# A decoder layer: VectorE instead of GpSimd makes the low halves of the gated results

## The chip, the core and the metric

The kernel runs as one program on one core of a Trainium2 chip. The metric is the device time of one execution in microseconds; a comparison gives the median of several runs. The core has five engines with queues of their own, each of which works strictly in order: TensorE (PE; its weight loads are shown apart as PEld), VectorE (DVE), ScalarE (ACT), GpSimd (POOL) and SyncE (SP, which only issues transfers here). They wait for one another on semaphores.

## The reference

A post-norm decoder layer: x is 16 sequences of 56 tokens, 512 wide, float32. Three parts follow one another: a state-space mixer (128 heads of 64 in 8 groups), a cross attention to 1500 keys per sequence, and a feed-forward part with routed low-rank additions. The change lies in the mixer:

```
h    = rmsnorm(x) * norm_w
proj = h @ in_proj_w.T                      # gate, hid, B, C, dt
hBC  = silu(causal_conv(proj[hid,B,C], taps=4))
y    = diagonal part of the scan + Dp * hid  # one chunk of 56 tokens, so no carried state
yg   = y * silu(gate)
ygr  = yg * rsqrt(mean over the 1024 channels of a group(yg^2) + eps)
out  = x + (ygr * gnorm_w) @ out_proj_w.T
```

## The kernel before

The mixer's products are made in float32 quality from two rounded halves: an operand a is kept as a high half (rounded by a copy to fp32r, made by ScalarE) and a low half (a minus the high half), and a product is high·high + high·low + low·high, three TensorE matmuls. For the input weights the halves are `w_hi`, `w_lo`, for the output weights `wo_hi`, `wo_lo`, for the gated result `y_hi`, `y_lo`.

The mixer runs over 8 groups g of 8 chunks; a chunk c is 128 channels (two heads) by 896 tokens. A group is written out as 8 steps st, and every engine has its own list of calls for a step. The lists are software-pipelined by hand:

- TensorE: `project` (L1113) of the hidden channels of chunk st into `proj[0]`, `transpose_hid` (L1143) of chunk st-1, `project` of the gate channels of chunk st into `proj[1]`, then `y_product` (L1156) of chunk st-1. In step 0 there are two more projections in front (B and C) and `cb_product` (L1168). After step 1 comes `second_half(g)`, after step 5 `first_half(g)`: output passes of 7 token tiles by 12 matmuls (L1181) over four chunks, the chunks 4 to 7 of the group before and the chunks 0 to 3 of this one. An output pass starts when `y_low` and `wo_low` of its first three chunks are there, and its tenth matmul (c=3) also waits for the fourth chunk's. A `project` into `proj[0]` first waits (`conv_tap`) until VectorE's taps have read the last content of that bank.
- VectorE: `add_skip` (L794, two instructions) and `multiply_gate` (L807) of chunk st-2, which make `yg`; `weigh` (L847) and `scale_hid` (L825, two) of chunk st-1; `taps` (L780, three) of chunk st; `wo_low` (L814) of chunk st-2; `differences` (L837) of chunk st+3. After step 1 it adds the output pass into `part` and `acc` (`add_output`, L875 and L878), in front of which `group_squares` (L860 to L865) finishes the group's mean square, of which GpSimd takes the power (L426).
- ScalarE: `distance`, in steps 1 and 5 the exponentials of four chunks (L615), `y_high` (L582) and `squares` (L589/L593) of chunk st-2, `split_high` (L521), `wo_high` (L600), `first_tap` (L555) of chunk st from the bank, `split_high`, `silu` and `silu_gate` (L567), and after step 5 the copies of the output pass (L666).
- GpSimd: `y_low` (L414) of chunk st-2, `split_low` (L398), `add_squares` (L421) of chunk st-2, `split_low`.

`yg` and `gate` have two buffers, `y_hi`, `y_lo`, `wo_hi`, `wo_lo` four. `add_skip` of a chunk waits for `y_low` of the chunk two before it, whose `yg` buffer it writes. After the last group, steps 0 and 1 run once more for the last two chunks (`live` is false), and the last `second_half` follows; then VectorE starts on the keys of the attention (`keys_part`, L886).

Of the kernel before, what the change touches and what calls it, by code (L numbers as in the profile page):

```python
# [15 lines left out]
f32 = mybir.dt.float32  # L16
f32r = mybir.dt.float32r
ALU = mybir.AluOpType
# [12 lines left out]
CT = 8  # L31
# [25 lines left out]
def layer_kernel(nc, A):  # L57
    ctx = ExitStack()
    with ctx:
        def sb(name, shape, dt=f32, stack=ctx):  # L60
            return stack.enter_context(nc.sbuf_tensor(name, shape, dt))
# [4 lines left out]
        def sem(name):  # L66
            return ctx.enter_context(nc.semaphore(name))
# [33 lines left out]
        yg = sb("yg", [P, 2, TOK], f32, mix)  # L101
# [9 lines left out]
        y_hi = sb("y_hi", [P, 4, TOK], f32r, mix)  # L111
        y_lo = sb("y_lo", [P, 4, TOK], f32r, mix)
# [76 lines left out]
        s = {n: sem(n) for n in names}  # L189
# [8 lines left out]
        def wait(eng, semaphore, per, g, k):  # L198

            if isinstance(g, int):  # L200
                if per * g + k > 0:
                    eng.wait_ge(semaphore, per * g + k)
            else:
                eng.wait_ge(semaphore, g * per + k)

        def within(g, c):

            return not isinstance(g, int) or 0 <= g * CT + c < GROUPS * CT

        def has_group(g):  # L210
            return not isinstance(g, int) or g < GROUPS
# [4 lines left out]
        def seqs(ap):  # L216

            return ap.rearrange("p (b i) -> p b i", b=SEQS)

        def bank_seqs(t):  # L220

            return t.rearrange("p h (b i) -> p (h b) i", i=PAD)[:, :, 0:LEN]
# [144 lines left out]
        def _(pool):  # L367
            g_ = nc.gpsimd
# [23 lines left out]
            def split_low(g, idx):  # L392
                if not w_exists(g, idx):
                    return
                wait(pool, s["w_high"], WT, g, idx + 1)
                wait(pool, s["w_used"], WT, g, idx - 2)
                slot = idx % 3
                g_.tensor_tensor(w_lo[:, slot, :], w_raw[:, slot, :], w_hi[:, slot, :].bitcast(f32),  # L398
                                 ALU.subtract).then_inc(s["w_low"], 1)
# [7 lines left out]
            pool.wait_ge(s["residual_loaded"], 16)  # L407
            g_.tensor_tensor(acc[:], acc[:], acc[:], ALU.add).then_inc(s["residual_set"], 1)

            def y_low(g, c):  # L410
                if not within(g, c):
                    return
                wait(pool, s["y_high"], CT, g, c + 1)
                g_.tensor_tensor(y_lo[:, c % 4, :], yg[:, c % 2, :], y_hi[:, c % 4, :].bitcast(f32),  # L414
                                 ALU.subtract).then_inc(s["y_low"], 1)

            def add_squares(g, c):
                if not within(g, c) or c % CT == 0:
                    return
                wait(pool, s["sq_done"], CT, g, c + 1)  # L420
                g_.tensor_tensor(out=sqsum[:], in0=sq[:], in1=sqsum[:], op=ALU.add).then_inc(s["sqsum_done"], 1)  # L421

            def group_rms(g):

                wait(pool, s["ms_done"], 1, g, 0)
                g_.tensor_tensor(rg[:], ms[:], epsc[:], ALU.pow).then_inc(s["rg_done"], 1)  # L426

            def group(g, steps=CT):
                for st in range(steps):
                    if st == 0:  # L430
                        split_low(g, 2)
                    y_low(g, st - 2)
                    if st == 0:
                        split_low(g, 3)
                    split_low(g, 4 + 2 * st)
                    add_squares(g, st - 2)
                    split_low(g, 5 + 2 * st)
                    if st == 1 and not (isinstance(g, int) and g == 0):
                        group_rms(g)
            over_groups(pool, group)  # L440
            group(GROUPS, 2)


# [289 lines left out]
        def _(dve):  # L733
            v = nc.vector
# [37 lines left out]
            def taps(g, idx, col, m):  # L772

                dst, src = seqs(conv[:, m % 2, :]), bank_seqs(proj[idx % 2])
                for sh in range(1, TAPS):
                    if sh == 1:
                        wait(dve, s["tap0_done"], 10, g, m + 1)
                    else:
                        wait(dve, s["conv_tap"], 30, g, 3 * m + sh - 1)
                    v.scalar_tensor_tensor(out=dst[:, :, sh:LEN], in0=src[:, :, 0:LEN - sh],  # L780
                                           scalar=conv_w[:, bass.ds(col, 1), TAPS - 1 - sh],
                                           in1=dst[:, :, sh:LEN], op0=ALU.mult,
                                           op1=ALU.add).then_inc(s["conv_tap"], 1)
# [17 lines left out]
            def multiply_gate(g, c):  # L801

                if not within(g, c):
                    return
                wait(dve, s["gate_done"], CT, g, c + 1)
                wait(dve, s["yres_done"], CT, g, c + 1)
                v.tensor_tensor(yg[:, c % 2, :], yg[:, c % 2, :], gate[:, c % 2, :],  # L807
                                ALU.mult).then_inc(s["p_done"], 1)

            def wo_low(g, c):  # L810
                if not within(g, c):
                    return
                wait(dve, s["wo_high"], CT, g, c + 1)
                v.scalar_tensor_tensor(out=wo_lo[:, c % 4, :], in0=wo_raw[:, c % 2, :],  # L814
                                       scalar=gnorm[:, bass.ds(g * CT + c, 1)],
                                       in1=wo_hi[:, c % 4, :].bitcast(f32), op0=ALU.mult,
                                       op1=ALU.subtract).then_inc(s["wo_low"], 1)
# [22 lines left out]
            def weigh(g, c):  # L840

                if not within(g, c):
                    return
                wait(dve, s["exp_done"], CT, g, c + 1)
                wait(dve, s["y_done"], CT, g, c)
                wait(dve, s["cbm_done"], 1, g, 1 if c >= 0 else 0)
                v.scalar_tensor_tensor(  # L847
                    out=mixw[:], in0=decay[:, c % 4, :].rearrange("p (h q i) -> p h q i", h=2, i=LEN), scalar=1.0,
                    in1=bc(cbm[:], 1, 2), op0=ALU.mult, op1=ALU.mult).then_inc(s["m_done"], 1)
# [56 lines left out]
            def group(g, steps=CT):  # L906
                live = has_group(g)
                first = isinstance(g, int) and g == 0
                for st in range(steps):
                    add_skip(g, st - 2)  # L910
                    if live:
                        multiply_gate(g, st - 2)
                    weigh(g, st - 1)
                    if not live:
                        scale_hid(g, st - 1)
                        multiply_gate(g, st - 2)
                        if st == 0:
                            wo_low(g, -2)
                            wo_low(g, -1)
                    if live and st == 0:  # L920
                        taps(g, 0, g + GROUPS * CT, 0)
                        taps(g, 1, g + GROUPS * CT + GROUPS, 1)
                    if live:
                        scale_hid(g, st - 1)
                        taps(g, 2 + 2 * st, g * CT + st, 2 + st)
                        wo_low(g, st - 2)
                    if first and st == 0:
                        dve.wait_ge(s["cst_evac"], 4)
                        for c in range(3):
                            differences(0, c)  # L930
                    differences(g, st + 3)
                    if not live and st == 1:
                        v.memset(bank[:, 3, 0:KJ * SQ].rearrange("p (j i) -> p j i", i=SQ)[:, :, KP - 3 * SQ:SQ],
                                 LOWEST).then_inc(s["lowest_set"], 1)
                        dve.wait_ge(s["p_done"], GROUPS * CT)
                        keys_part(0, 0, 0)
                        keys_part(0, 0, 1)
                    if st == 1 and not first:
                        group_squares(g)
                        for t in range(TT):  # L940
                            add_output(g, t)
                            if not live:
                                norm1_stats(t)
                    if live and st == 0:
                        mask_cb(g)
            over_groups(dve, group)
            group(GROUPS, 2)


# [473 lines left out]
```

## Time and profile before

| | |
|---|---|
| median of 3 runs | 1488.67 us (1488.58 to 1489.81) |
| the profiled execution | 1492.33 us, its span 1490.6 us |
| PE busy | 1424.6 us (96%) |
| DVE busy | 996.9 us (67%) |
| ACT busy | 751.9 us (50%) |
| POOL busy | 501.6 us (34%) |
| granted TensorE clock, mean | 0.981 of full speed |

Busy time is summed over the instructions of an engine; the span is what the profile covers of the execution, 1.7 us less than its time. The eight groups of the mixer fill about 20 to 1190 us of the span and repeat every 144.55 us; steps 2 to 5 of one of them lie between 357.7 and 405.2 us. The attention takes the rest.

### The profile page before, as it was taken

How to read it: one execution, taken by the hardware profiler on the slowest of the kernel's cores; microseconds unless marked ns; L12 is line 12 of the kernel's file. 1: busy time of each engine (PE TensorE's matmuls, PEld its weight loads, DVE VectorE, ACT ScalarE, POOL GpSimd, SP SyncE). 2: the span in 40 equal slices, each digit the busy share in tenths (PEclk: the TensorE clock that was granted, in tenths of full speed). 3: DMA queues.
4: the chain of work that ended last, by engine and by line, in shares of the span. 5: the costliest groups of instructions: out<-in, count | busy, mean ns of one | idle time of the engine just before them, and what ended most of it. 6: DMA issues, size and time to landing. Idle time of an engine off the chain costs nothing.

```text
span 1490.6 us, 29598 instructions
## 1 busy us (share of the span) xinstructions
PE 1424.6 (96%) x12540; PEld 1164.9 (78%) x12540; DVE 996.9 (67%) x1312; ACT 751.9 (50%) x1003; POOL 501.6 (34%) x368
## 2 busy tenths in 40 slices
PE   5899999999999999999999999999999779999895
PEld 4798989898889888888988898989898554445452
DVE  5774768476847675676577566747683776888764
ACT  5764636563746364636554564455455344533340
POOL 5252435242534243433343343425243320112001
PEclk9999999999999999999999999999999889999997
DMA  4431213121312131222122221222130455566600
GB/s 149 121 104 53 80 56 99 54 89 42 97 58 86 46 102 54 73 58 89 55 72 65 83 72 54 84 64 86 40 97 23 184 202 207 207 255 259 178 19 13
DMA packets 53345, 142.57 MB, mean 96 GB/s; under 512 B 9777, under 2 KB 9905, under 8 KB 46951
## 3 DMA queue, kind: packets, MB, share of 16 engines
q1 hardware_dynamic: 51518, 137.01, 27.9%
q0 software_dynamic: 1696, 3.67, 0.8%
q8 instruction: 99, 1.62, 0.5%
q14 instruction: 32, 0.26, 0.1%
HBM read 136.53 MB, written 2.29 MB: 93 GB/s over the span
## 4 chain that ended last, share of the span: by engine, by line
PE 85%; issue 7%; DVE 4%; DMA 2%; ACT 1%; POOL 1%; POOLq 0%; ACTq 0%; DVEq 0%
PE bank L1113 46%; PE bank L1181 21%; PE bank L1156 5%; PE bank L1143 4%; PE bank L1336 3%; PE bank L1285 2%; PE bank L1309 2%; DMA x1p<-acc 1%; DVE conv L780 1%; PE bank L1305 1%; PE bank L1168 1%; PE bank L1324 0%; DVE part L741 0%; DMA part<-in_x 0%; PE bank L1192 0%
## 5 line engine op out<-in xcount | busy, mean ns | idle before, releaser
L1113 PE MATMUL bank<-h_hi,w_hi 128*128 128x448 f32 x1152 | 338.1, 375 | 2.2 <-DVE conv L780 2.2
L414 POOL TENSOR_TENSOR y_lo<-yg,y_hi 128x896 fp32r<-128x896 f32 x64 | 136.2, 2127 | 581.5 <-ACT y_hi L582 541.4
L1113 PE MATMUL bank<-h_lo,w_hi 128*128 128x448 f32 x1152 | 328.0, 366 | 0.0
L1113 PE MATMUL bank<-h_hi,w_lo 128*128 128x448 f32 x1152 | 327.2, 365 | 0.0
L780 DVE SCALAR_TENSOR_TENSOR conv<-bank,conv_w,conv 128x880 f32<-128x880 f32 (+2 forms) x240 | 267.9, 1117 | 85.2 <-ACT conv L555 79.4
L1113 PEld LDWEIGHTS bank<-h_hi,w_lo 128*128 128x128 f32 x1152 | 216.8, 188 | 17.4
L1113 PEld LDWEIGHTS bank<-h_lo,w_hi 128*128 128x128 f32 x1152 | 216.9, 188 | 17.1
L398 POOL TENSOR_TENSOR w_lo<-w_raw,w_hi 128x512 fp32r<-128x512 f32 x144 | 188.3, 1308 | 119.0 <-ACT w_hi L521 117.5
L1113 PEld LDWEIGHTS bank<-h_hi,w_hi 128*128 128x128 f32 x1152 | 208.2, 188 | 20.0 <-DVE conv L780 2.6
L825 DVE TENSOR_TENSOR hd_dt<-bank,dt_j 128x512 f32<-128x512 f32 x128 | 82.3, 685 | 209.0 <-PE bank L1143 209.0
L1181 PE MATMUL bank<-wo_hi,y_hi 128*128 128x512 f32 x448 | 178.6, 399 | 7.9 <-POOL y_lo L414 3.8
L1181 PE MATMUL bank<-wo_lo,y_hi 128*128 128x512 f32 x448 | 176.5, 394 | 0.0
L1181 PE MATMUL bank<-wo_hi,y_lo 128*128 128x512 f32 x448 | 176.0, 393 | 0.0
L582 ACT ACTIVATE y_hi<-yg 128x896 fp32r<-128x896 f32 x64 | 60.9, 951 | 205.0 <-DVE yg L807 204.7
L562 ACT ACTIVATE hid<-conv 128x896 f32<-128x896 f32 x64 | 61.0, 953 | 150.4 <-DVE conv L780 150.2
L421 POOL TENSOR_TENSOR sqsum<-sq,sqsum 128x896 f32<-128x896 f32 x56 | 119.8, 2140 | 0.0
L1181 PEld LDWEIGHTS bank<-wo_hi,y_hi 128*128 128x128 f32 x448 | 85.1, 190 | 29.9 <-issue 6.2
L555 ACT ACTIVATE conv<-bank,conv_b,conv_w 128x896 f32<-128x896 f32 x80 | 87.0, 1088 | 31.7 <-PE bank L1113 31.6
L1285 PE MATMUL bank<-keysT,qT 32*64 32x384 f32 (+1 forms) x2048 | 88.0, 485 | 13.2 <-DVE keysT L886 9.6
L1181 PEld LDWEIGHTS bank<-wo_hi,y_lo 128*128 128x128 f32 x448 | 85.2, 190 | 18.3
L1181 PEld LDWEIGHTS bank<-wo_lo,y_hi 128*128 128x128 f32 x448 | 85.3, 190 | 17.1
L1285 PEld LDWEIGHTS bank<-keysT,qT 32*64 32x64 f32 x2048 | 52.0, 133 | 49.7 <-issue 33.0
(161 smaller groups left out, 1884.7 us busy)
## 6 DMA issues: line engine op xcount, KB each, us to landing
w_raw<-in_w_in SPq DMA_DIRECT2D x144, 256.0 KB, 2.9
decay<-cs_scratch SPq DMA_DIRECT2D x128, 196.0 KB
ring_a<-in_context SPq DMA_DIRECT2D x24, 1024.0 KB, 8.6
ring_b<-in_context SPq DMA_DIRECT2D x21, 1024.0 KB
wo_raw<-in_w_out SPq DMA_DIRECT2D x64, 256.0 KB, 2.7
ring_b<-in_context SPq DMA_DIRECT2D x3, 896.0 KB
acc<-in_x SPq DMA_DIRECT2D x1, 1792.0 KB, 9.2
out<-z POOLq DMA_DIRECT2D x16, 112.0 KB, 3.4
```

The lines of the kernel that those rows point to most:

```text
L398: g_.tensor_tensor(w_lo[:, slot, :], w_raw[:, slot, :], w_hi[:, slot, :].bitcast(f32), ALU.subtract).then_inc(s["w_low"], 1)
L414: g_.tensor_tensor(y_lo[:, c % 4, :], yg[:, c % 2, :], y_hi[:, c % 4, :].bitcast(f32), ALU.subtract).then_inc(s["y_low"], 1)
L421: g_.tensor_tensor(out=sqsum[:], in0=sq[:], in1=sqsum[:], op=ALU.add).then_inc(s["sqsum_done"], 1)
L555: a(seqs(conv[:, m % 2, :]), bank_seqs(proj[idx % 2]), ACT.Identity, bias=conv_b[:, bass.ds(col, 1)], scale=conv_w[:, bass.ds(col, 1), TAP ...
L562: a(real(dst), seqs(conv[:, m % 2, :]), ACT.Silu).then_inc(s["silu_done"], 1)
L582: a(y_hi[:, c % 4, :], yg[:, c % 2, :], ACT.Copy).then_inc(s["y_high"], 1)
L780: v.scalar_tensor_tensor(out=dst[:, :, sh:LEN], in0=src[:, :, 0:LEN - sh], scalar=conv_w[:, bass.ds(col, 1), TAPS - 1 - sh], in1=dst[:, :, ...
L825: v.tensor_tensor(hd_dt[:, 4 * r:4 * r + 4, :].rearrange("p q (h d) -> p q h d", h=2), yt[:, r, :].rearrange("p (q h d) -> p q h d", q=4, ...
L1113: last = mm(place, w[:, k * P:(k + 1) * P], x[:, k, half * HALF:(half + 1) * HALF], start=(k == 0 and i == 0), stop=(k == KT - 1 and i == 2))
L1156: last = mm(yt[HD * h:HD * (h + 1), b, pair * PAD:pair * PAD + LEN], hd_dt[own_rows, pair, HD * h:HD * (h + 1)], mixw[own_rows, h, pair, : ...
L1181: last = mm(ob[:, b, :], y[:, c, tok], w[:, c, :], start=(c == 0 and i == 0), stop=(c == 3 and i == 2))
L1285: last = mm(scores[PAD * q:PAD * (q + 1), row, :].rearrange("p (j i) -> p j i", i=SQ)[:, :, 0:n], qT[lo:lo + SQ, b // 4, b % 4, PAD * q:PA ...
```

## The change

VectorE gets the instruction that GpSimd had, with the same operands and the same wait for `y_high`: in a live step between `taps` and `wo_low`, in the two last steps behind `multiply_gate`.

```diff
 GpSimd, per step:
                     if st == 0:
                         split_low(g, 2)
-                    y_low(g, st - 2)
                     if st == 0:
                         split_low(g, 3)
 VectorE:
+            def y_low(g, c):
+                if not within(g, c):
+                    return
+                wait(dve, s["y_high"], CT, g, c + 1)
+                v.tensor_tensor(y_lo[:, c % 4, :], yg[:, c % 2, :], y_hi[:, c % 4, :].bitcast(f32),
+                                ALU.subtract).then_inc(s["y_low"], 1)
...
                     if not live:
                         scale_hid(g, st - 1)
                         multiply_gate(g, st - 2)
+                        y_low(g, st - 2)
                         if st == 0:
                             wo_low(g, -2)
                             wo_low(g, -1)
...
                     if live:
                         scale_hid(g, st - 1)
                         taps(g, 2 + 2 * st, g * CT + st, 2 + st)
+                        y_low(g, st - 2)
                         wo_low(g, st - 2)
```

## Rows read from the trace of the kernel before

**Rows 1.** The page: the chain that ended last, shares by engine
```profile
PE 85%; issue 7%; DVE 4%; DMA 2%; ACT 1%; POOL 1%; POOLq 0%; ACTq 0%; DVEq 0%
```

**Rows 2.** The page's costliest groups: busy, mean ns of one | idle before, releaser
```profile
L1113 PE MATMUL bank<-h_hi,w_hi 128*128 128x448 f32 x1152 | 338.1, 375 | 2.2 <-DVE conv L780 2.2
L414 POOL TENSOR_TENSOR y_lo<-yg,y_hi 128x896 fp32r<-128x896 f32 x64 | 136.2, 2127 | 581.5 <-ACT y_hi L582 541.4
...
L1113 PEld LDWEIGHTS bank<-h_hi,w_lo 128*128 128x128 f32 x1152 | 216.8, 188 | 17.4
```

**Rows 3.** Waits, whole span: who waited for whom: us in total, times, longest
```profile
DVE hd_dt L825 <- PE bank L1143: 209.0, 55, 20.2
...
PE bank L1181 <- POOL y_lo L414: 3.8, 1, 3.8
```

**Rows 4.** The chain in order of time (start, us, what), 20 to 420 us
```profile
104.21 5.06 PE bank L1113 x24
...
369.54 5.06 PE bank L1113 x24
...
381.42 5.06 PE bank L1113 x24
...
393.30 5.06 PE bank L1113 x24
...
405.18 14.96 PE bank L1181 x65
```

**Rows 5.** VectorE in order of time, 312 to 372 us: start, us, line, operation [idle before]
```profile
341.58 0.69 DVE L875 TENSOR_TENSOR part<-bank,part 128x512 f32<-128x512 f32 x1 [1.94 <-PE bank L1181]
...
359.29 1.27 DVE L794 SCALAR_TENSOR_TENSOR yg<-hid,skip,bank 128x448 f32<-128x448 f32 x2
...
365.74 3.42 DVE L780 SCALAR_TENSOR_TENSOR conv<-bank,conv_w,conv 128x880 f32<-128x880 f32 x3 [1.25 <-ACT conv L555]
```

**Rows 6.** VectorE in order of time, 372 to 412 us
```profile
377.18 3.42 DVE L780 SCALAR_TENSOR_TENSOR conv<-bank,conv_w,conv 128x880 f32<-128x880 f32 x3 [0.82 <-ACT conv L555]
380.52 0.99 DVE L814 SCALAR_TENSOR_TENSOR wo_lo<-wo_raw,gnorm,wo_hi 128x512 fp32r<-128x512 f32 x1
...
382.43 1.26 DVE L794 SCALAR_TENSOR_TENSOR yg<-hid,skip,bank 128x448 f32<-128x448 f32 x2
383.79 1.09 DVE L807 TENSOR_TENSOR yg<-yg,gate 128x896 f32<-128x896 f32 x1
...
388.87 3.42 DVE L780 SCALAR_TENSOR_TENSOR conv<-bank,conv_w,conv 128x880 f32<-128x880 f32 x3 [0.63 <-ACT conv L555]
...
394.14 1.26 DVE L794 SCALAR_TENSOR_TENSOR yg<-hid,skip,bank 128x448 f32<-128x448 f32 x2
...
402.14 3.42 DVE L780 SCALAR_TENSOR_TENSOR conv<-bank,conv_w,conv 128x880 f32<-128x880 f32 x3 [2.02 <-ACT conv L555]
405.48 0.74 DVE L814 SCALAR_TENSOR_TENSOR wo_lo<-wo_raw,gnorm,wo_hi 128x512 fp32r<-128x512 f32 x1
```

**Rows 7.** ScalarE in order of time, 372 to 412 us
```profile
384.92 0.96 ACT L582 ACTIVATE y_hi<-yg 128x896 fp32r<-128x896 f32 x1 [1.42 <-DVE yg L807]
...
387.75 1.08 ACT L555 ACTIVATE conv<-bank,conv_b,conv_w 128x896 f32<-128x896 f32 x1
```

**Rows 8.** GpSimd in order of time, 372 to 412 us
```profile
379.67 1.28 POOL L398 TENSOR_TENSOR w_lo<-w_raw,w_hi 128x512 fp32r<-128x512 f32 x1
```

**Rows 9.** VectorE in order of time, 43 to 130 us (group 0, its step 5)
```profile
104.28 1.27 DVE L794 SCALAR_TENSOR_TENSOR yg<-hid,skip,bank 128x448 f32<-128x448 f32 x2
```

**Rows 10.** VectorE in order of time at the mixer's end, 1126 to 1215 us
```profile
1176.91 4.56 DVE L814 SCALAR_TENSOR_TENSOR wo_lo<-wo_raw,gnorm,wo_hi 128x512 fp32r<-128x512 f32 x2 [1.63 <-ACT wo_hi L600]
...
1183.89 4.62 DVE L886 STREAM_TRANSPOSE keysT<-ring_a 128x1024 f32<-128x1024 f32 x4
1190.14 0.39 DVE L860 TENSOR_TENSOR picked<-bank,own 128x224 f32<-128x224 f32 x1 [1.63 <-PE bank L1192]
```

**Rows 11.** GpSimd in order of time, the same stretch
```profile
1176.34 2.08 POOL L414 TENSOR_TENSOR y_lo<-yg,y_hi 128x896 fp32r<-128x896 f32 x1 [9.66 <-ACT y_hi L582]
```

More of the change, by code:

```diff
@@ L408, in _ @@
             g_.tensor_tensor(acc[:], acc[:], acc[:], ALU.add).then_inc(s["residual_set"], 1)
[L410 to L415, printed above, removed]
             def add_squares(g, c):
```

## The prediction

> **What bounds the kernel now.** I read the chain that ended last, then the costliest groups, then the waits, and last each engine's instructions in order of time in one group. 85% of the chain is TensorE [rows 1], and the largest product group, 1152 matmuls with 338.1 us, had only 2.2 us of idle time in front of it [rows 2]: in the mixer TensorE runs through, and its bubbles are all somebody else could give back. GpSimd stands idle for 581.5 us in front of its 64 `y_low` (136.2 us of work) [rows 2]; it is not late. VectorE waits 209.0 us for TensorE's transposes, in 55 waits, the longest 20.2 us [rows 3]. So by the averages the change moves work from an engine with slack to another with slack. The order in time tells more. TensorE needs 11.88 us for a step (369.54, 381.42, 393.30, 405.18) [rows 4]. VectorE and ScalarE run a loop beside it. Let D be the start of `add_skip` and S that of the taps of a step. From D, VectorE makes the skip and the gate (its gate begins at 383.79 and takes 1.09), ScalarE goes on at 384.92 with `y_high`, squares and two copies and ends the first tap at 387.75 + 1.08 = 388.83, and the taps start at 388.87 [rows 6, 7]. That is S - D = 6.44 us (388.87 - 382.43), and none of it waits for TensorE. From S, taps, `wo_low` and `differences` lead to the next D: 394.14 - 388.87 = 5.27 us [rows 6]. The loop takes 11.71 us, 0.17 less than TensorE's step. VectorE's idle times inside it (0.63 us in front of the taps at 388.87) are waits for the loop's own ScalarE part, so new work there is not absorbed by them. This is the resource that the change loads.
>
> **The new instruction.** The trace has no `y_low` on VectorE. The nearest row is the gate product: same operation class, 128x896, both inputs and the output in SBUF, 1.09 us [rows 6]. Three taps recorded as 3.42 us are followed after 3.34 us (377.18 to 380.52) [rows 6], so an instruction delays the next by 0.08 less than its record: 1.01 us. Below, `wo_low` shows that the fp32r output costs nothing extra (0.74 us for 512 elements). Bounds: 0.74 us, the same kind of output with 512 elements, and 1.09 + 1.28 = 2.37, if it had to sit out a whole `split_low` of GpSimd [rows 8]. I take 1.01.
>
> **What it gives back.** `wo_low` takes 0.74 us at 405.48 and 0.99 at 380.52, where GpSimd's `split_low` (379.67 + 1.28 = 380.95) overlaps it [rows 6, 8]. At the mixer's end two of them take 4.56 us beside GpSimd's `y_low` that began at 1176.34 [rows 10, 11]. GpSimd loses 2.13 us of work in front of each `split_low`, so that one ends earlier (in these steps about 9.4 us after D by ScalarE's copies, while `y_low` starts at D + 6.44 + 3.34 = 9.78), and I take 0.25 back in steps 3 and 4. Bounds: nothing, or 0.25.
>
> The Trainium skill says in "SBUF — State Buffer", section "SBUF: two separate sides", that VectorE with two SBUF inputs and GpSimd share a port pair, and that the pair is "an exclusive lock, not a bandwidth split", held for the whole instruction. The trace agrees in its two places: at 1176.91 the first `wo_lo` had to sit out the rest of a 2.08 us instruction [rows 10, 11]. The rule speaks against this change, because `y_low` becomes one more VectorE instruction that can be shut out, or can shut GpSimd out; by the placing above it finds the port free with 0.4 us to spare, so here the rule changes no term, and it is the third rival below.
>
> **The sum in a group.** Step 2 starts afresh behind the output pass: D = 359.29, S = 365.74 [rows 5]. From there:
> - next D (step 3) was 377.18 - 6.44 = 370.74; it is 1.01 later, 371.75. S = 378.19, the taps end at 381.61. The next projection, due at 381.42, must wait for them. With about 0.2 for the hand-over and a weight load (188 ns [rows 2]) it is 0.39 late.
> - D (step 4) = 378.19 + 5.27 + 1.01 - 0.25 = 384.22, 1.79 later than 382.43. S = 390.66, taps end 394.08, with the hand-over 394.28 against 393.30: TensorE is 0.98 late.
> - D (step 5) = 390.66 + 6.03 = 396.69. Here ScalarE also makes exponentials, and S - D = 402.14 - 394.14 = 8.00: S = 404.69. `wo_low`, now behind `y_low`, ends at 404.69 + 3.34 + 1.01 + 0.74 = 409.78, with the hand-over 409.98. The output pass, due at 405.18, starts at 406.16, and its tenth matmul, nine of some 0.23 us later (14.96 us for 65 [rows 4]), at 408.23: it waits 1.75 us.
> - The pass ends 0.98 + 1.75 = 2.73 us late. In other words VectorE falls back by 1.01 + 0.76 + 0.76 + 1.01 = 3.54 us over four steps, and 0.8 of it were spare.
>
> Behind the pass VectorE has long caught up. In steps 6, 7 and 0 it falls back again, but it starts with D long over: the next D is 1.01 later, then 2 us at most, against slack of 1 us and more at the taps; step 0, with two more projections, makes it up. In step 1 `group_squares` comes some 1.9 us later; the first `add_output` had waited 1.94 us for TensorE [rows 5], and TensorE needs it only a tile later. I count nothing, with 0.3 us per group as the bound. Groups 1 to 7 lose 2.73 each, 19.1. In group 0 step 5 begins with D only 0.07 behind the projection (104.28 to 104.21), not 0.84 (394.14 to 393.30) [rows 4, 6, 9], and VectorE had waited for TensorE in front: about 1 us more is spare, and I take 1.7. That makes 20.8.
>
> **The end of the mixer.** Now the last `y_low` costs 1.09 and not 2.08, and the two `wo_low` (4.56 us) are no longer shut out by a GpSimd `y_low`; TensorE's own wait for it was 3.8 us [rows 3, 10]. The last gate comes about 2 us earlier. But the key transposes stand between `y_low` and `group_squares`: moved up to about 1183.7, their 4.62 us end at 1188.3, and the squares start there and not at 1190.14 [rows 10]. The gain is 1.8 us. Nothing else changes: SyncE's loads of w wait for `split_low`, which only comes sooner; its load of the output weight waits for `wo_low` of an earlier chunk, a step before; `add_skip`'s wait for `y_low` is now met by queue order; and `y_low`'s wait for `y_high` is met in live steps, because ScalarE makes `y_high` before the first tap that the taps waited for. In the two last steps VectorE waits about 1 us for it, inside the sum above.
>
> Total: 20.8 - 1.8 = +19.0 us. The profiled execution (1492.33) would take 1511.3; it stands 3.7 above the median of the runs. On the median it is 1488.7 + 19.0 = 1507.7 us.
>
> **The rivals.**
> 1. The averages are right (chance 0.07): VectorE's 209 us of waiting [rows 3] take up 64 times 1.01, and only the end counts: 1488.7 - 1.8 = 1486.9 us, not slower. It needs a loop below 11.88 us, so `y_low` for 0.17 us or less, or a ScalarE part that starts before the gate product; against it, `y_high` at 384.92 starts right behind the gate's end [rows 6, 7]. At 1486.9 it lies within 0.2% (3 us), which is what a measurement of this kernel can tell from none.
> 2. Only the output pass is hit (0.12): the projections find their bank in time because the loop has more play than I see, and the pass loses some 1.5 us each: 8 x 1.5 - 1.8 = +10, 1499 us.
> 3. `y_low` collides with GpSimd (0.11): if `split_low` or `add_squares` lies later than I place them, it loses up to 1.3 us. For half of that in each of four steps, 2.6 us per group come on top: 8 x 2.6 = 21 more, 1529 us. For it: such overlaps occur in the trace (380.52); against it: GpSimd has one instruction fewer.
> 4. The forecast (0.70). Without the 0.25 given back twice it is 8 x 0.5 = 4 more, with the 0.3 at the second pass 2 more; with 0.1 us less for the instruction 0.4 x 8 = 3 less, with hand-overs at 0.1 another 2.5 less. Its own range is 1502 to 1514.
>
> The range reaches down to the second rival and not up to the third's middle: 1499 to 1515. Slower by over 0.2%: 0.92; within 0.2%: 0.06; faster: 0.02.
>
> **What would show it.** In the changed kernel's trace: `y_lo` on VectorE, 64 times near 1.09 us; `wo_lo` of steps 3 and 4 back at 0.74; TensorE's waits for the taps (L780) up from 2.2 us to about 0.98 x 7, near 7 us; its waits for `wo_lo` in the first output pass near 1.5 to 1.75 us, eight times; a group's period 147.3 and not 144.55 us; the last `picked` 1.8 us closer to the last gate's group. The prediction is wrong if the period stays at 144.55, if TensorE waits in other places (a low half of w, the second pass), or if the waits drop the granted clock in the mixer, which would cost far more than they do.

## The result, and the profile after

| | before | changed |
|---|---|---|
| median | 1488.62 us (4 runs) | 1507.21 us (4 runs, 1506.30 to 1508.77) |
| ratio, 95% interval | | 1.0128 [1.0115, 1.0140] |
| profiled execution, its span | 1492.33, 1490.6 us | 1508.77, 1507.0 us |
| DVE / POOL busy | 996.9 / 501.6 us | 1050.7 / 367.0 us |

The change makes the kernel 18.6 us slower (1.3%); forecast were 19.0 us and 1507.7 us. The page of the changed kernel, in the form of [rows 1] and [rows 2] (shares of the chain; then line, engine, operation, out<-in, count | busy, mean ns | idle before, releaser):

```profile
PE 65%; DVE 13%; issue 12%; ACT 7%; DMA 2%; POOL 1%; ACTq 0%; DVEq 0%; POOLq 0%
...
L1115 PE MATMUL bank<-h_hi,w_hi 128*128 128x448 f32 x1152 | 338.6, 375 | 6.1 <-DVE conv L772 6.1
...
L1183 PE MATMUL bank<-wo_hi,y_hi 128*128 128x512 f32 x448 | 179.3, 400 | 18.3 <-DVE wo_lo L814 15.0
```

TensorE's share of the chain fell from 85% to 65%, and VectorE and ScalarE stand in it with 13% and 7%. A chain that goes through three engines in turn, in a kernel whose TensorE is busy for 95% of the span, fits a loop beside the bound engine that has become the longer one; e1 to e3 test that. The matmuls themselves take as long as before (338.6 against 338.1 us); what is new stands in the idle time in front of them: 6.1 us for the taps (before 2.2) and 15.0 us for `wo_low`, of which 2.7 lie in the last output pass. One of the eight waits of the first output passes, in TensorE's order of time:

```profile
413.62 0.39 PE L1183 MATMUL bank<-wo_hi,y_lo 128*128 128x512 f32 x1
415.44 0.47 PE L1183 MATMUL bank<-wo_hi,y_hi 128*128 128x512 f32 x1 [1.43 <-DVE wo_lo L814]
```

From here on the length of such a wait is the spacing of the two starts less the usual 0.23 us: here 1.82 - 0.23 = 1.6 us. The idle time in the brackets is some 0.2 us less, because a matmul's record is longer than the spacing.

VectorE in order of time in the changed kernel, steps 2 to 5 of the group of [rows 5] and [rows 6] (start, us, line, operation [idle before <-releaser]):

```profile
364.79 1.27 DVE L786 SCALAR_TENSOR_TENSOR yg<-hid,skip,bank 128x448 f32<-128x448 f32 x2
...
371.23 3.42 DVE L772 SCALAR_TENSOR_TENSOR conv<-bank,conv_w,conv 128x880 f32<-128x880 f32 x3 [1.25 <-ACT conv L547]
374.57 1.08 DVE L807 TENSOR_TENSOR y_lo<-yg,y_hi 128x896 fp32r<-128x896 f32 x1
375.57 0.74 DVE L814 SCALAR_TENSOR_TENSOR wo_lo<-wo_raw,gnorm,wo_hi 128x512 fp32r<-128x512 f32 x1
...
377.24 1.26 DVE L786 SCALAR_TENSOR_TENSOR yg<-hid,skip,bank 128x448 f32<-128x448 f32 x2
...
383.69 3.42 DVE L772 SCALAR_TENSOR_TENSOR conv<-bank,conv_w,conv 128x880 f32<-128x880 f32 x3 [1.78 <-ACT conv L547]
...
388.02 0.75 DVE L814 SCALAR_TENSOR_TENSOR wo_lo<-wo_raw,gnorm,wo_hi 128x512 fp32r<-128x512 f32 x1
...
389.69 1.26 DVE L786 SCALAR_TENSOR_TENSOR yg<-hid,skip,bank 128x448 f32<-128x448 f32 x2
...
396.13 3.43 DVE L772 SCALAR_TENSOR_TENSOR conv<-bank,conv_w,conv 128x880 f32<-128x880 f32 x3 [1.78 <-ACT conv L547]
...
402.14 1.27 DVE L786 SCALAR_TENSOR_TENSOR yg<-hid,skip,bank 128x448 f32<-128x448 f32 x2
...
410.15 3.42 DVE L772 SCALAR_TENSOR_TENSOR conv<-bank,conv_w,conv 128x880 f32<-128x880 f32 x3 [2.35 <-ACT conv L547]
413.50 1.14 DVE L807 TENSOR_TENSOR y_lo<-yg,y_hi 128x896 fp32r<-128x896 f32 x1
414.56 0.74 DVE L814 SCALAR_TENSOR_TENSOR wo_lo<-wo_raw,gnorm,wo_hi 128x512 fp32r<-128x512 f32 x1
```

VectorE still has idle time in front of every set of taps: in step 2 as much as before (1.25 us), in the three other steps more (1.78 for 0.63 in step 4). It is not slack: VectorE there waits for ScalarE, which had waited for VectorE's gate product.

### The profile page after: what moved, and what is told of

It reads as the page before. It is cut to its first block, busy times and chain, and to the rows that moved or that the text cites. A ratio compares the mean times of both kernels' runs of the same rounds, so it can differ in the third digit from the quotient of the medians.

```text
span 1507.0 us, 29598 instructions
## 1 busy us (share of the span) xinstructions
PE 1428.2 (95%) x12540; PEld 1164.5 (77%) x12540; DVE 1050.7 (70%) x1376; ACT 753.8 (50%) x1003; POOL 367.0 (24%) x304
## 3 DMA queue, kind: packets, MB, share of 16 engines
q8 instruction: 99, 1.62, 0.5%
## 4 chain that ended last, share of the span: by engine, by line
PE 65%; DVE 13%; issue 12%; ACT 7%; DMA 2%; POOL 1%; ACTq 0%; DVEq 0%; POOLq 0%
PE bank L1115 34%; PE bank L1183 19%; DVE conv L772 4%; PE bank L1158 3%; PE bank L1145 2%; PE bank L1338 2%; DMA x1p<-acc 2%; ACT conv L547 2%; DVE y_lo L807 2%; ACT sq L585 1%; PE bank L1311 1%; DVE decay L837 1%; DVE wo_lo L814 1%; ACT wo_hi L592 1%; DVE keysT L886 1%
## 5 line engine op out<-in xcount | busy, mean ns | idle before, releaser
L1115 PE MATMUL bank<-h_hi,w_hi 128*128 128x448 f32 x1152 | 338.6, 375 | 6.1 <-DVE conv L772 6.1
L513 ACT ACTIVATE w_hi<-w_raw 128x512 fp32r<-128x512 f32 x144 | 88.0, 617 | 0.0
```

Of the source, the lines that this page charges most:

```text
L513: a(w_hi[:, idx % 3, :], w_raw[:, idx % 3, :], ACT.Copy).then_inc(s["w_high"], 1)
L1115: last = mm(place, w[:, k * P:(k + 1) * P], x[:, k, half * HALF:(half + 1) * HALF], start=(k == 0 and i == 0), stop=(k == KT - 1 and i == 2))
```

## The experiments

Nine runs were made; e7 is the changed kernel once more and e8 is e4 once more. They came in three sets: e1 to e4, then e5 to e8, then e9. The kernel before had a median of 1488.47 us in each of the first two and of 1486.95 in the last, and each ratio is against the one of its own set.

| kernel | median | ratio, 95% interval |
|---|---|---|
| e1, all low halves in front of `scale_hid` | 1486.07 | 0.9982 [0.9970, 0.9993] |
| e2, only step 5 there | 1497.97 | 1.0063 [1.0045, 1.0081] |
| e3, all but step 5 there | 1487.55 | 0.9988 [0.9975, 1.0000] |
| e4, GpSimd makes them too | 1517.00 | 1.0198 [1.0174, 1.0223] |
| e6, VectorE makes half the columns | 1493.95 | 1.0037 [1.0023, 1.0050] |
| e7, changed kernel again | 1507.57 | 1.0129 [1.0110, 1.0149] |
| e8, e4 again | 1515.64 | 1.0185 [1.0168, 1.0202] |
| e5, e1 with later key transposes | 1483.22 | 0.9967 [0.9955, 0.9978] |
| e9, a longer wait at the pass | 1523.39 | 1.0238 [1.0220, 1.0257] |

**Is it the work or its place?** e1, e2 and e3 are one edit with different sets of steps, for e1 all eight, for e2 `(5,)`, for e3 all but 5:

```diff
                     weigh(g, st - 1)
+                    if live and st in (0, 1, 2, 3, 4, 5, 6, 7):
+                        y_low(g, st - 2)
...
                         taps(g, 2 + 2 * st, g * CT + st, 2 + st)
-                        y_low(g, st - 2)
+                        if st not in (0, 1, 2, 3, 4, 5, 6, 7):
+                            y_low(g, st - 2)
```

> Against the changed kernel, VectorE makes the same 64 low halves, but in live steps before scale_hid, right behind weigh, instead of between the taps and wo_low. Loop theory (the loss is the place: behind the taps the instruction lengthens the VectorE-ScalarE loop from 11.71 us to 12.4 and more, and in front of scale_hid it lies beside ScalarE's copies, where VectorE waited anyway): the whole loss goes, the group's period is 144.55 us again, TensorE's waits for the taps are back near 2 us and those for wo_lo near 0 to 4; the end of the mixer stays 1.8 us earlier than in the kernel before: 1486.9 us. Rival (the loss is the amount of work on VectorE, 64 x 1.09 us more): no change against the changed kernel, near 1507 us. Rival (contention with GpSimd on the way): somewhere between, with wo_lo or y_lo above 1.09 us.

Measured: 1486.07 us, 2.4 less than the kernel before and 21 less than the changed one, with the same 64 instructions on VectorE. In the chain of e1 two second output passes of neighbouring groups lie 144.54 us apart (start, us, what):

```profile
192.46 19.31 PE bank L1186 x84
...
337.00 19.31 PE bank L1186 x84
```

VectorE in order of time in e1 shows where the instruction went:

```profile
383.02 1.08 DVE L847 SCALAR_TENSOR_TENSOR mixw<-decay,cbm 128x896 f32<-128x896 f32 x1
384.13 1.09 DVE L807 TENSOR_TENSOR y_lo<-yg,y_hi 128x896 fp32r<-128x896 f32 x1
385.40 1.29 DVE L825 TENSOR_TENSOR hd_dt<-bank,dt_j 128x512 f32<-128x512 f32 x2 [0.19 <-PE bank L1148]
387.09 3.43 DVE L772 SCALAR_TENSOR_TENSOR conv<-bank,conv_w,conv 128x880 f32<-128x880 f32 x3 [0.39 <-ACT conv L547]
```

It fills the stretch in which ScalarE works off its copies; `hd_dt` still waits 0.19 us for TensorE behind it. So the place makes the whole loss, and the amount of work on VectorE is out as its cause. Of the 2.4 us that e1 gains on the kernel before, 1.8 were expected from the end of the mixer, where its trace and that of the changed kernel alike are 1.9 us ahead.

> As the changed kernel, but in step 5 alone the low half is made before scale_hid. Loop theory: steps 2 to 4 still fall back, TensorE is 0.98 us late at the output pass, and wo_low of step 5 ends 1.01 us sooner, so the wait at the tenth matmul falls from 1.75 to 0.74 us: 1.72 us per group in groups 1 to 7, 0.7 in group 0, less 1.8 at the end: +10.9, 1499.5 us. Rival (only the last step in front of the pass counts, all loss is that wo_low comes behind y_low): 1487 us. Rival (amount of work): 1507 us.

Measured: 1497.97 us, +9.5 for +10.9 expected. In e2's chain the group's period is 146.28 us (339.54 - 193.26), 1.73 more than before, where 1.72 was expected:

```profile
193.26 19.31 PE bank L1186 x84
339.54 19.31 PE bank L1186 x84
```

> The mirror of that: in step 5 the low half stays between the taps and wo_low, in all other live steps it is made before scale_hid. Loop theory: VectorE enters step 5 on time, wo_low ends 1.01 us later than before and is 0 to 0.2 us late for the tenth matmul: 1486.9 to 1488.3 us. So of the 1.75 us that a group waits at the output pass hardly any is owed to step 5 alone: the losses do not add up, they are what is left when 3.5 us of lateness meet 0.8 us of slack. Rival (only the last step counts): 1507 us. If the terms simply added, 1487 + (1507 - 1499.5) = 1494.5 us.

Measured: 1487.55 us; TensorE waits in none of the passes of groups 0 to 7, and the period is 144.55 (336.94 - 192.39). So moving step 5 alone back saves 9.2 us (1507.2 to 1498.0), and with the other steps moved back already, the late step 5 costs 1.5 us by the medians (1487.55 and 1486.07) and nothing by the period. The parts don't add up, because the slack in front of the output pass takes up one late instruction of 1.0 us but not four.

```profile
192.39 19.30 PE bank L1186 x84
...
336.94 19.31 PE bank L1186 x84
```

**How much slack?** e6 gives VectorE the columns 0 to 447 and GpSimd the rest, so that nothing is left out:

```diff
 GpSimd, at its old place in live steps:
+                wait(pool, s["y_high"], CT, g, c + 1)
+                g_.tensor_tensor(y_lo[:, c % 4, HALF:TOK], yg[:, c % 2, HALF:TOK],
+                                 y_hi[:, c % 4, HALF:TOK].bitcast(f32), ALU.subtract).then_inc(s["y_low_first"], 1)
...
 VectorE's y_low:
+                if has_group(g):
+                    wait(dve, s["y_low_first"], CT, g, c + 1)
-                v.tensor_tensor(y_lo[:, c % 4, :], yg[:, c % 2, :], y_hi[:, c % 4, :].bitcast(f32),
+                n = HALF if has_group(g) else TOK
+                v.tensor_tensor(y_lo[:, c % 4, 0:n], yg[:, c % 2, 0:n], y_hi[:, c % 4, 0:n].bitcast(f32),
                                 ALU.subtract).then_inc(s["y_low"], 1)
```

> As the changed kernel, but in live steps VectorE makes only the columns 0 to 447 of each low half between the taps and wo_low, and GpSimd makes the columns 448 to 895 at its old place. A VectorE instruction of 448 columns takes 0.62 us and delays the next by 0.54. Loop theory with its slack: VectorE falls back by 4 x 0.54 - 2 x 0.25 = 1.66 us up to the output pass, 0.83 of it is spare, TensorE loses 0.83 us per group in groups 1 to 7 and nothing in group 0, and the projections don't wait: 7 x 0.83 - 1.8 = +4.0, 1492.6 us against 1488.6. Rival (each us of VectorE work costs the same, so half the work costs half): +9.3, 1498 us.

Measured: 1493.95 us, +5.5, between the two but nearer to the loop with slack (+4.0) than to proportion (+9.3). The trace is clearer: the period is 145.46 us (337.89 - 192.43), 0.91 more than before (expected 0.83), and the first pass of group 0 hardly waits:

```profile
192.43 19.31 PE bank L1195 x84
337.89 19.31 PE bank L1195 x84
```

**What is GpSimd's relief worth?** e4 has the same GpSimd instruction as e6, but with all columns, and VectorE makes all columns again.

> As the changed kernel, but in live steps GpSimd makes the low half as well, at its old place, and VectorE then makes it again between the taps and wo_low (the same values; it also waits for GpSimd's, which is done long before). So VectorE's work and place are those of the changed kernel and only GpSimd's relief is gone. If the 0.25 us that I took back in steps 3 and 4 is real (GpSimd's split_low shuts VectorE's instruction out of a shared port for its last quarter of a microsecond), y_lo in those steps takes about 1.33 us and not 1.08, and a group loses 0.5 us more: 8 x 0.5 = 4, 1511 us. Rival (GpSimd doesn't matter): 1507 us. If GpSimd's later split_low holds up TensorE as well: above 1515 us.

Measured: 1517.00 us, 6 more than expected and beyond the 1515 at which a later `split_low` was to hold up TensorE. That rival is out all the same: in e4's trace TensorE waits nowhere for a `w_lo`. The part of the port that VectorE and GpSimd share is as expected in kind: in steps 3 and 4 of e4 `y_lo` takes 1.39 and 1.38 us, where `w_lo` of GpSimd lies over its start, and `wo_lo` is free. VectorE, then GpSimd:

```profile
385.86 1.39 DVE L818 TENSOR_TENSOR y_lo<-yg,y_hi 128x896 fp32r<-128x896 f32 x1
387.18 0.74 DVE L825 SCALAR_TENSOR_TENSOR wo_lo<-wo_raw,gnorm,wo_hi 128x512 fp32r<-128x512 f32 x1
...
398.63 1.38 DVE L818 TENSOR_TENSOR y_lo<-yg,y_hi 128x896 fp32r<-128x896 f32 x1
```

```profile
385.01 1.30 POOL L398 TENSOR_TENSOR w_lo<-w_raw,w_hi 128x512 fp32r<-128x512 f32 x1
...
397.79 1.27 POOL L398 TENSOR_TENSOR w_lo<-w_raw,w_hi 128x512 fp32r<-128x512 f32 x1
```

That is 0.3 us a step in two steps, and e4's period was 0.6 us longer than the changed kernel's. It explains 5 us of the 9.8 between the medians. For the rest both ran again on one chip:

> The changed kernel itself once more, beside the next one, to size the price of GpSimd's relief on one chip: 1507 us. Group period 147.3 us.

> The kernel in which GpSimd makes the low halves too and VectorE again. Its groups took 0.65 us longer than the changed kernel's in the trace (147.95 against 147.30), 4.7 us in all; its median was 9.8 us longer. If the port alone is at work, the difference on one chip is 4 to 5.5 us, 1512 us, and the other 4 to 5 us were the attention's, whose length differs by up to 6 us from run to run with its stretches at half clock. If it comes out at 9 to 10 us again, something besides the groups has become slower.

Measured: 1507.57 and 1515.64 us, 8.1 us apart: more than the port's 5 us again. In e8's trace 3 us lie in two of the eight first passes. TensorE stands still for 2.07 us in front of the tenth matmul of the pass at 262.7, and then works at half clock. Two stretches of e8 (us, busy time of each engine, granted clock, DMA share, GB/s):

```profile
core 0: us, PE busy (x) PEld busy (x) DVE busy (x) ACT busy (x) POOL busy (x), PEclk, DMA share, GB/s
267.50:270.90 3.40, 3.40 (x10) 2.65 (x9) 3.30 (x5) 1.15 (x2) 0.00 (x0) 0.51 0.26 77
262.00:286.00 24.00, 22.09 (x138) 17.94 (x129) 8.97 (x10) 8.50 (x13) 2.71 (x2) 0.93 0.16 51
```

**Does a longer wait bring the clock down?** e9 lengthens the wait and nothing else:

```diff
                         y_low(g, st - 2)
-                        wo_low(g, st - 2)
+                        if st != 5:
+                            wo_low(g, st - 2)
...
                     differences(g, st + 3)
+                    if live and st == 5:
+                        wo_low(g, st - 2)
```

> As the changed kernel, but in step 5 wo_low is issued behind differences and not in front of it, so that the wait at the tenth matmul of each first output pass grows from about 1.8 to about 2.8 us; the loop's length stays. In the kernel that makes the low halves twice, two of eight waits of about 2.3 us were followed by 3.4 us at the lower granted clock, in which the matmuls came 0.43 instead of 0.23 us apart (1.8 us lost each); behind the changed kernel's waits no such stretch is in its trace. If the length of the wait decides, nearly all eight passes now show it: 8 x (1.0 + 1.8) = 22 more, 1529 us. If the two stretches were chance: 8 x 1.0 = 8 more, 1515 us.

Measured: 1523.39 us, 16.2 more than the changed kernel's 1507.21 (17.8 more, if each is taken against the kernel before of its own set), for 22 and 8 expected. Seven of the eight waits grew, to 2.6 to 2.8 us; in group 7 there are no `differences` left for `wo_low` to stand behind. Six of the seven were followed by a stretch at the lower clock; in the two traces of the changed kernel, with eight waits of 1.6 to 1.8 us each, none was. TensorE in order of time in e9 (the wait, and both spacings):

```profile
417.39 0.39 PE L1186 MATMUL bank<-wo_hi,y_lo 128*128 128x512 f32 x1
420.23 0.73 PE L1186 MATMUL bank<-wo_hi,y_hi 128*128 128x512 f32 x1 [2.45 <-DVE wo_lo L814]
...
422.46 0.63 PE L1186 MATMUL bank<-wo_hi,y_lo 128*128 128x512 f32 x1
422.88 0.63 PE L1186 MATMUL bank<-wo_hi,y_hi 128*128 128x512 f32 x1
...
423.95 0.40 PE L1186 MATMUL bank<-wo_hi,y_hi 128*128 128x512 f32 x1
424.19 0.39 PE L1186 MATMUL bank<-wo_lo,y_hi 128*128 128x512 f32 x1
```

In e9's chain, a group's period is 148.33 us without such a stretch (347.83 - 199.50) and 149.92 with one (497.75 - 347.83), against 147.30 in the changed kernel, so 1.0 us for the wait and 1.6 for the clock:

```profile
199.50 19.30 PE bank L1186 x84
347.83 19.31 PE bank L1186 x84
497.75 19.31 PE bank L1186 x84
```

The sum is 7 x 1.0 + 6 x 1.6 = 16.6 us; in the traces the last of the first passes ends 16.8 us later in e9 than in the changed kernel. So the length of the wait decides for the most part. What spared one wait of 2.6 us, and why of the waits of 2.07 us two of three brought the clock down in e8's trace and none of three in e4's, stays open. The stretches begin up to 1.4 us behind the end of the wait, so it may also matter when a wait comes; no run varies that alone.

With it the difference between the traces of e7 and e8 can be split. Between the first `picked` (197 to 199 us) and the last, e8 takes 7.4 us more: 7 x 0.6 of port and twice 1.6 of clock. The two spans differ by 7.6 us, but only because two other parts cancel: ahead of that e8 is 1.9 us quicker (at 41 us TensorE was at half clock for 6.8 us in e7 and not in e8), and behind the last `picked` it takes 2.1 us longer, for which no run gives the cause. So the port is shown as a part of the 8.1 us between the medians, the clock as a part in one execution, and how the rest of the medians' distance comes about is not shown. The one profiled execution of e4, its shortest at 1514.08 us, has no such stretch at all. Its two longest, 1519.22 and 1520.09 us, had a mean granted clock of 0.978 and 0.979 for its 0.984, which fits more such stretches, but e8's longest execution had e8's highest clock (0.984).

**A version that beats both.** The key transposes at the mixer's end held up the last mean square. e5 is e1 with one more edit:

```diff
                         keys_part(0, 0, 0)
-                        keys_part(0, 0, 1)
                     if st == 1 and not first:
                         group_squares(g)
+                        if not live:
+                            keys_part(0, 0, 1)
```

> As the kernel with all low halves made before scale_hid in live steps (1486.1 us), and besides the second pair of the first key transposes is issued behind group_squares, not in front of it. VectorE then reaches the group's last mean square 1.7 us sooner, the two transposes (2.3 us) lie mostly beside GpSimd's power (1.5 us), and the last output pass is fed about 1.0 us sooner: 1485.1 us, 3.4 us or 0.23% faster than the kernel before. Rival (the start of the attention is bound by the key transposes, not by the output pass): no change, 1486 us.

Measured: 1483.22 us, 5.25 us or 0.33% faster than the kernel before. VectorE in e5:

```profile
1185.31 0.39 DVE L860 TENSOR_TENSOR picked<-bank,own 128x224 f32<-128x224 f32 x1 [0.71 <-PE bank L1198]
...
1186.24 2.36 DVE L886 STREAM_TRANSPOSE keysT<-ring_a 128x1024 f32<-128x1024 f32 x2
1188.52 0.65 DVE L875 TENSOR_TENSOR part<-bank,part 128x512 f32<-128x512 f32 x1
```

In e1 `picked` began at 1186.71 and the first addition at 1189.38, so the order gives 0.9 us for the 1.0 expected. The medians of e1 and e5, from two chips, differ by 2.8 us. Their traces lie 4.1 us apart, and most of the rest arises in the first stretch of the attention: it takes 40.6 us in e1 (1208.35 to 1248.94) and 38.1 in e5 (1207.53 to 1245.65), at a mean granted clock of 0.79 and 0.83; e1 has 3.4 us more at half clock there, some 1.7 us of work. Whether the new order or chance spared e5 that stretch is not shown.

## Why the prediction was right, point by point

**The loop.** Taken from step 2's start (359.29 before, 364.79 after), each point forecast for VectorE in the first output pass's four steps came within 0.05 us: next D 371.75 forecast, 377.24 - 5.50 = 371.74 measured; S 378.19 and 378.19; D 384.22 and 384.19; S 390.66 and 390.63; D 396.69 and 396.64; S 404.69 and 404.65; end of `wo_low` 409.78 and 409.80 (414.56 + 0.74 - 5.50). S - D is 6.44 again (371.23 - 364.79), which shows that ScalarE's part of the loop was a delay to be added and not slack. e1 shows by the other side that the same instruction is free where ScalarE's part hides it.

**The price of the instruction.** 1.01 us taken, 1.00 measured (374.57 to 375.57), its record 1.08. The relief was real: `wo_lo` of steps 3 and 4 is back at 0.75. The port was not quite free, as I had it: in 15 of the 64 places, step 5 of every group among them, a `split_low` still overlaps the start of `y_lo` by 0.2 us, and `y_lo` takes 1.14 to 1.15 (413.50 above). That is 0.06 us each. e4 and e8 show the port from the other side, 0.3 us in each of two steps.

**TensorE.** In four of the groups 1 to 7 the output pass began 0.88 us late and then waited 1.8 us, in the three others, the group shown above among them, it began 1.07 us late and waited 1.6; the forecast was 0.98 and 1.75. So the split varies by 0.2 us and the sum does not. Group 0 lost 2.0 us in all (1.7). Between two second passes of the changed kernel's chain lie 491.35 - 344.05 = 147.30 us, forecast 147.3:

```profile
344.05 19.31 PE bank L1183 x84
...
491.35 19.31 PE bank L1183 x84
```

The second pass, for which I had allowed 0.3 us, lost nothing.

**The end of the mixer.** Forecast: 1.8 us back, because the key transposes stand in front of `group_squares`. Measured: 1.9 (the last of the first passes ends 22.05 us later than before, the last `picked` begins 20.16 later). In the changed kernel they run from 1205.74 without a gap to `picked` at 1210.30, as forecast; e5 shows that they were what was left in the way. VectorE, the rows that answer to [rows 10]:

```profile
1199.35 1.41 DVE L814 SCALAR_TENSOR_TENSOR wo_lo<-wo_raw,gnorm,wo_hi 128x512 fp32r<-128x512 f32 x2
...
1202.05 1.62 DVE L799 TENSOR_TENSOR yg<-yg,gate 128x896 f32<-128x896 f32 x1
1204.69 1.09 DVE L807 TENSOR_TENSOR y_lo<-yg,y_hi 128x896 fp32r<-128x896 f32 x1 [1.01 <-ACT y_hi L574]
...
1210.30 0.35 DVE L860 TENSOR_TENSOR picked<-bank,own 128x224 f32<-128x224 f32 x1
```

The two `wo_lo` take 1.41 us and not 4.56. A gate product now takes 1.62 for 1.09, and GpSimd's `sqsum` lies over its first 0.67 us:

```profile
1200.45 2.27 POOL L414 TENSOR_TENSOR sqsum<-sq,sqsum 128x896 f32<-128x896 f32 x1 [12.99 <-ACT sq L585]
```

So the loss moved on by one instruction, at a sixth of its size (0.53 us for 3.15).

**Where the profiled executions differ from the sum.** They lie 16.4 us apart, 2.6 less than forecast. Up to `picked` it is 1210.30 - 1190.14 = 20.2, of which 0.8 are at the kernel's start, where the first projection of the chain begins at 44.36 and not at 43.59. Behind it the changed kernel took 3.8 us less. In the attention, which the change does not touch, the kernel before was granted a mean clock of 0.88 behind 1400 us and the changed one 0.93: its trace has 6.8 us at half clock from 1413.9 on that the other has not, some 3.4 us of work. The medians lie 18.6 us apart; which stretches the executions behind them had is not known, since one of each kernel was profiled.

**The rivals.** That VectorE's idle time absorbs the work (0.07) fell with the result, and e1 shows its condition: it holds at another place in the list. That only the output pass is hit (0.12) is out, since TensorE also lost 0.9 to 1.1 us in the steps. The collision with GpSimd (0.11) occurred in live steps only as the 0.06 us told above; where GpSimd keeps its old work, e4 shows 5 us in the groups, not 21.

**What I left out of the sum and warned of.** A fall of the clock behind the waits. No row told how long a wait may be before that happens, so that none came was luck. The changed kernel lies just short of it: at waits of 2.07 us, 0.3 longer than its own, it came in two of six, and at 2.6 us and more in six of seven. Each cost 1.6 us, less than the wait before it, where the prediction feared far more.

## What to carry to other kernels

An engine's idle time is slack only where nothing that it feeds comes back to it: add up the loop through all engines and compare it with the bound engine's step; here 11.71 against 11.88 us left room for 0.17, while the page showed VectorE idle for 33% of the span. An instruction moved to a busier engine should stand where that engine waits for another one's share of the same loop: the same 64 instructions made the kernel 18.6 us slower behind the taps and cost nothing in front of `scale_hid`, where the kernel was 2.4 us faster than before. Losses of a loop that falls back over several steps meet the slack only once, so they don't add up: undoing one of them tells little of what the others cost.

## What the runs showed of the hardware that was not expected

A standstill of TensorE of 2 us or more in the midst of steady matmuls can bring the granted clock from 2.4 to 1.2 GHz for 3.4 us: after none of sixteen waits of 1.6 to 1.8 us in the two traces of the changed kernel, none of ten of 1.9 us in e4's and e8's, two of three of 2.07 us in e8's but none of three in e4's, and six of seven of 2.6 to 2.8 us in e9's. The stretch lasted 3.4 us each time, whatever the wait. In such a stretch a matmul of 512 columns follows the last after 0.43 us and not 0.23, and the pass loses some 1.6 us on top of the wait.
